# Expert weights split in twelve passes of the attention loop and kept in DRAM as high and low halves; the last image's attention in another order

### What is the reference?

```python
h = edges(gray(x))                                   # Scharr filters, 256 tokens of 256 per image
xn = rms_norm(layernorm(h))                          # 16 heads of 64, window of 64 keys
q, k, v = split(xn @ w_qkv.T)
h = h + softmax(mask(rope(q) @ rope(k).T)) @ v @ w_out.T
x = layernorm(h)                                     # 16 experts
w = softmax(where(mask(normed(x) @ normed(sim) - sigmoid(gates)) > 0, gated, -inf))
q, k, v = (einsum('ne,neh->nh', w, einsum('nc,ech->neh', x, p)) for p in (q_proj, k_proj, v_proj))
o = softmax(q @ k.T / sqrt(128)) @ v                 # one head of 128, per image
h = h + einsum('enh,ehc->nc', einsum('ne,nh->enh', w, o), o_proj)
```

### What was edited?

In each of the twelve passes of the attention loop, a piece of 128 x 1024 of the expert weights is loaded into the spare tile `wo_raw`, split in place by ScalarE and VectorE, and stored in a DRAM tensor `split` (128 x 2 x 12288). Each expert is later loaded from it in one DMA, both halves at once, straight into `me`: experts 3, 4, 5 during the attention of image 14, then 0, 1, 2, 6, 7, then 8, 9, and 10 to 15 after the last output projection's product. The splits of the experts by ScalarE and VectorE behind the loop are gone; the four chunks of `w_moe_out` are still split there. The router's constants are loaded before the last move of rotated queries and keys. In the last image's attention all engines have a new order; the router of the first image runs before its end, and the last group's output projection comes after the second expert step.

```diff
+        PIECE, PIECES = 1024, 12
+        split = nc.dram_tensor("split", [P, 2, EXPERTS * CT * EXPERT_COLS], F32).ap()
+        piece_parts = wo_raw[:, :, :].rearrange("p a c -> p (a c)").rearrange("p (h c) -> p h c", h=2)
+        piece_high, piece_low = piece_parts[:, 0, :], piece_parts[:, 1, :]
...
+        FREE_EXPERTS, NEXT_EXPERTS, MOVED_EXPERTS, LAST_EXPERTS = (3, 4, 5), (0, 1, 2, 6, 7), (8, 9), range(10, EXPERTS)
...
+        def load_expert(eng, e):
+            cols = slice(e * CT * EXPERT_COLS, (e + 1) * CT * EXPERT_COLS)
+            eng.dma_start(me[:, e, :, :, :].bitcast(F32).rearrange("p h a c -> p h (a c)"), split[:, :, cols])\
+                .then_inc(me_loaded[e], 16)
...
+            def load_piece(n):
+                sp.wait_ge(wo_lo_ready, PAIRS // 2)
+                sp.wait_ge(spare_free, 16 * n)
+                sp.dma_start(piece_low[:, :], w_moe.rearrange("p e a c -> p (e a c)")[:, bass.ds((n - 1) * PIECE, PIECE)]).then_inc(piece_loaded, 16)
+
+            def store_piece(n):
+                sp.wait_ge(piece_low_done, n)
+                sp.dma_start(split[:, :, bass.ds((n - 1) * PIECE, PIECE)], piece_parts).then_inc(spare_free, 16)
+
             def body(n, edges, load):
                 for g in range(GROUPS):
+                    in_loop = not isinstance(n, int)
...
+                    if isinstance(n, int) and n == IMAGES - 2 and g == GROUPS - 1:
+                        load_constants()
                     move_rotated(n + 1, g)
                     move_values(n + 1, g)
+                    if in_loop and g == 0:
+                        load_piece(n)
+                    if in_loop and g == GROUPS - 1:
+                        store_piece(n)
             bodies_a(sp, body, lambda n: None)
-
-
-            sp.wait_ge(v_done, GROUPS * IMAGES)
+            sp.wait_ge(rope_mul, 2 * GROUPS * IMAGES)
             sp.wait_ge(rope_add, 2 * GROUPS * IMAGES)
+            for e in NEXT_EXPERTS:
+                load_expert(sp, e)
             for g in range(GROUPS):
                 sp.wait_ge(moved[g], 16 * MOVES * IMAGES)
-            sp.dma_start(sim_t[:, :, :], sim.rearrange("(a p) e -> p a e", p=P)).then_inc(m_const_loaded, 16)
...
+            for e in MOVED_EXPERTS:
+                load_expert(sp, e)
+            sp.wait_ge(out_done, IMAGES)
+            for e in LAST_EXPERTS:
+                load_expert(sp, e)
...
+            def piece_split_high(n):
+                act.wait_ge(piece_loaded, 16 * n)
+                nc.scalar.activation(piece_high.bitcast(F32R), piece_low, ACT.Copy).then_inc(piece_high_done, 1)
...
+                    if isinstance(n, int) and n == IMAGES - 2 and g < len(FREE_EXPERTS):
...
+                        load_expert(act, FREE_EXPERTS[g])
                     if g:
                         split_o(n, g - 1)
                         values(n + 1, g - 1)
+                        if g == 2 and not isinstance(n, int):
+                            piece_split_high(n)
...
             def last_body(n):                                    # VectorE
...
-                    if 3 <= p:
-                        low_part(dve, 2 * (p - 3))
-                        low_part(dve, 2 * (p - 3) + 1)
...
+                for step in range(3):
+                    m_statistics(dve, 0, step)
+                dve.wait_ge(m_const_loaded, 48)
+                nc.vector.tensor_tensor(sim_sq[:, :, :], sim_t[:, :, :], sim_t[:, :, :], ALU.mult)\
+                    .then_inc(sim_squared, 1)
+                split_o(n - 1, GROUPS - 1)
+                masks(2)
...
+                masks(3)
+                m_layer_norm(dve, 0, 0)
+                inverse_total(n, 2)
+                masks(4)
+                residual(dve, n - 1)
+                inverse_total(n, 3)
...
+                inverse_total(n, 7)
+                split_o(n, 2)
+                for piece in range(5, 11):
+                    router(dve, 0, piece)
                 m_split_x_low(dve, 0, 0)
                 m_split_x_low(dve, 0, 1)
                 split_o(n, GROUPS - 1)
-                dve.wait_ge(setup_step, 2)
-                for piece in range(6):
-                    router(dve, 0, piece)
-                residual(n)
...
             def body(n, edges, load):                            # VectorE
...
+                    if g == GROUPS - 1 and not isinstance(n, int):
+                        dve.wait_ge(piece_high_done, n)
+                        nc.vector.tensor_tensor(piece_low.bitcast(F32R), piece_low, piece_high,
+                                                ALU.subtract).then_inc(piece_low_done, 1)
...
             def last_body(n):                                    # TensorE
...
+                scores_ready(n, 1)
+                attend(n - 1, GROUPS - 1)
+                scores(n, 1)
+                transpose_p(n, 0)
...
+                scores_ready(n, 2)
+                scores(n, 2)
+                transpose_p(n, 1)
+                project_out(pe, n - 1, GROUPS - 1)
+                attend(n, 0)
+                pe.wait_ge(sim_summed, 1)
+                m_transpose_x(pe, 0)
+                transpose_p(n, 2)
+                scores_ready(n, 3)
+                scores(n, 3)
+                transpose_p(n, 3)
+                project_out(pe, n, 0)
+                attend(n, 1)
+                transpose_p(n, 4)
                 logits(pe, 0)
-                project_out(n, GROUPS - 1)
+                transpose_p(n, 5)
+                project_out(pe, n, 1)
+                attend(n, 2)
+                transpose_p(n, 6)
+                transpose_p(n, 7)
+                project_out(pe, n, 2)
+                attend(n, 3)
...
                 if isinstance(m, int) and m == 0 and t == 0:
-                    pe.wait_ge(m_lo_ready, e + 1)
+                    pe.wait_ge(me_loaded[e], 16)
...
                 expert_step(0, k)
+                if k == 1:
+                    project_out(pe, IMAGES - 1, GROUPS - 1)
```

More of the change, by code:

```diff
@@ L180, in build @@
         w_lo_ready = sem("w_lo_ready")
-        wo_loaded = sem("wo_loaded")
+        spare_free = sem("spare_free")
+        piece_loaded = sem("piece_loaded")
+        piece_high_done = sem("piece_high_done")
+        piece_low_done = sem("piece_low_done")
+        me_loaded = [sem(f"me_loaded{e}") for e in range(EXPERTS)]
         wo_hi_ready = sem("wo_hi_ready")
@@ L283, in build @@
         mo_t_lo = b_("mo_t_lo", [P, ROWS], F32R)
+        part = b_("part", [P, TT, EXPERT_COLS])
+        qkv = b_("qkv", [P, TT, EXPERT_COLS])
         me = b_("me", [P, EXPERTS, 2, CT, EXPERT_COLS], F32R)
@@ L389, in build @@
         summed = sem("summed")
[L391 to L404, removed]
-        def m_chunk(n):
[L408 to L414, removed]
+        def m_chunk(n):
+            return (w_moe_out[:, 4 * n:4 * n + 4, :], raw[:, n % M_SLOTS, :].rearrange("p (a c) -> p a c", a=4),
+                    mo_hi[:, 4 * n:4 * n + 4, :], mo_lo[:, 4 * n:4 * n + 4, :])
         def load_m_chunk(sp, n):
-            positive(sp, m_hi_ready, m_split_before(n))
-            positive(sp, m_lo_ready, m_split_before(n))
+            if n >= M_SLOTS:
+                sp.wait_ge(m_hi_ready, n - M_SLOTS + 1)
+                sp.wait_ge(m_lo_ready, n - M_SLOTS + 1)
             src, slot, _, _ = m_chunk(n)
-            sp.dma_start(slot, src).then_inc(m_raw_loaded[m_slot_of[n]], 16)
+            sp.dma_start(slot, src).then_inc(m_raw_loaded[n % M_SLOTS], 16)
         def m_rstd_root(pool, f):
@@ L442, in m_statistics @@
             if step == 0:
+                if isinstance(f, int) and f == 0:
+                    dve.wait_ge(v_done, GROUPS * IMAGES)
                 for t in range(TT):
@@ L483, in evacuate_x, with first_evacuate_x @@
                                  ACT.Copy).then_inc(m_x_done, 1)
+        def first_evacuate_x(dve):
+            dve.wait_ge(m_xt_done, 1)
+            nc.vector.tensor_copy(m_x[:, :, :], turn_bank[:, :].rearrange("p (a c) -> p a c", a=CT))\
+                .then_inc(m_x_done, 1)
         def m_split_x_high(act, f, t):
@@ L672, in load_first_stack, with project_out, residual @@
                         .then_inc(stack_loaded if t else upper_loaded, 16)
+        def project_out(pe, n, g):
+            pe.wait_ge(o_lo_done, GROUPS * n + g + 1)
+            if isinstance(n, int) and n == 0:
+                pe.wait_ge(wo_lo_ready, g + 1)
+            if g == 0:
+                positive(pe, resid_done, n)
+            for pair in range(2):
+                for t in range(TT):
+                    for s, w in ((o_hi, wo_hi), (o_hi, wo_lo), (o_lo, wo_hi)):
+                        first = g == 0 and pair == 0 and t == 0 and w is wo_hi and s is o_hi
+                        last = nc.tensor.matmul(out_bank[:, t * COLS:(t + 1) * COLS],
+                                                s[:, pair, t * P:(t + 1) * P], w[:, 2 * g + pair, :],
+                                                start=first, stop=(g == GROUPS - 1 and pair == 1),
```

(142 more changed lines are left out.)

52 lines of the change are left out of this document (11 added, 41 removed).

### Where does the old version spend its time?

The page is one execution under the profiler, slowest core; times in us unless marked ns, Lnnn a source line. Parts: engine busy times, 40 slices in busy tenths (PEclk is TensorE's granted clock), DMA queues, the critical chain, the costliest instruction groups (busy, mean ns, idle before and its releaser), DMA issues.

```text
span 1449.2 us, 34282 instructions
## 1 busy us (share of the span) xinstructions
PE 1403.1 (97%) x11796; PEld 1306.7 (90%) x11796; DVE 1136.7 (78%) x2684; ACT 471.7 (33%) x1578; POOL 407.9 (28%) x386
## 2 busy tenths in 40 slices
PE   4899999999999999979999999999999999999998
PEld 3699999999999999969999999999999999999996
DVE  5578887778777777777888778887888788778867
ACT  3465655665556665663200110011001100110003
POOL 2545555555555555541000000000000000000004
PEclk9899999999999999987999999999999999999999
DMA  7855554445455554343000000000000000000000
GB/s 203 189 124 125 112 118 115 113 117 117 118 118 126 119 126 104 76 142 100 30 8 1 7 7 7 0 7 7 7 0 7 7 7 0 7 7 7 0 8 16
DMA packets 90633, 91.00 MB, mean 63 GB/s; under 512 B 13016, under 2 KB 85979, under 8 KB 90587
## 3 DMA queue, kind: packets, MB, share of 16 engines
q1 hardware_dynamic: 75651, 73.00, 20.7%
q10 hardware_dynamic: 13752, 13.73, 4.0%
q0 software_dynamic: 1184, 3.68, 0.7%
HBM read 39.99 MB, written 8.43 MB: 33 GB/s over the span
## 4 chain that ended last, share of the span: by engine, by line
PE 93%; DVE 2%; DMA 2%; issue 1%; POOL 1%; SPq 1%; ACT 0%; ACTq 0%; DVEq 0%; POOLq 0%
PE bank L1819 36%; PE bank L1307 19%; PE bank L1864 11%; PE bank L1404 6%; PE bank L1386 5%; PE bank L1358 4%; PE bank L1367 4%; PE bank L1280 2%; PE bank L1852 1%; PE bank L1837 1%; PE bank L1882 1%; PE bank L514 1%; DMA stack<-padded 1%; PE bank L504 1%; PE bank L1829 0%
## 5 line engine op out<-in xcount | busy, mean ns | idle before, releaser
L1819 PE MATMUL bank<-me,mx_hi 128*128 128x384 f32 x2048 | 532.6, 341 | 0.0
L1819 PEld LDWEIGHTS bank<-me,mx_hi 128*128 128x128 f32 x2048 | 370.1, 188 | 19.7 <-DVE part L1650 0.4
L1650 DVE SCALAR_TENSOR_TENSOR part<-bank,share,part 128x384 f32<-128x384 f32 x448 | 275.9, 617 | 115.9 <-PE bank L1819 101.4
L1819 PE MATMUL bank<-me,mx_lo 128*128 128x384 f32 x1024 | 345.0, 337 | 0.0
L781 POOL TENSOR_TENSOR rotated<-own_part,other_part 128x512 f32<-128x512 f32 x128 | 163.6, 1299 | 256.1 <-DVE other_part L1085 161.0
L883 ACT ACTIVATE prob<-masked,neg_max 128x128 f32<-128x128 f32 x512 | 198.0, 391 | 5.0 <-DVE neg_max L1099 4.8
L1819 PEld LDWEIGHTS bank<-me,mx_lo 128*128 128x128 f32 x1024 | 192.5, 188 | 0.0
L1693 DVE SCALAR_TENSOR_TENSOR out_part<-bank,share_n,out_part 128x256 f32<-128x256 f32 x392 | 169.7, 477 | 11.5 <-PE bank L1864 7.2
L1532 POOL TENSOR_TENSOR work<-out_part 128x512 f32<-128x512 f32 x14 | 18.0, 1289 | 526.0 <-DVE out_part L1693 526.0
L1307 PE MATMUL bank<-x_hi,w_hi 128*128 128x256 f32 x512 | 152.4, 298 | 0.0
L786 POOL TENSOR_TENSOR prob<-prob,inv_total 128x512 f32<-128x512 f32 x128 | 139.1, 1100 | 37.4 <-DVE inv_total L1105 37.4
(11 more groups left out here) (198 smaller groups left out, 2764.2 us busy)
## 6 DMA issues: line engine op xcount, KB each, us to landing
qk<-rotated SPq DMA_DIRECT2D x512, 64.0 KB, 2.3
stack<-padded SPq DMA_DIRECT2D x45, 288.0 KB
x_in<-in_x ACTq DMA_DIRECT2D x16, 768.0 KB, 9.6
v_cross<-v SPq DMA_DIRECT2D x128, 64.0 KB, 2.0
padded<-gray SPq DMA_DIRECT2D x15, 258.0 KB, 2.8
out<-work POOLq DMA_DIRECT2D x14, 256.0 KB, 2.6
work<-in_w_moe SPq DMA_DIRECT2D x9, 384.0 KB, 4.0
raw<-in_w_moe SPq DMA_DIRECT2D x7, 384.0 KB, 3.5
```

Source lines behind the costliest of these rows:

```text
L1650: nc.vector.scalar_tensor_tensor(out=(qkv if e == EXPERTS - 1 else part)[:, t, :], in0=src, scalar=by, in1=part[:, t, :], op0=ALU.mult, op ...
L1819: last = nc.tensor.matmul(dst, s[:, ct, t * P:(t + 1) * P], w[:, e, ct, :], start=(n == 0), stop=(n == 3 * CT - 1))
```

### What were the times without the change?

| | before |
|---|---|
| median of 3 runs | 1446.02 us (1445.91 to 1447.19) |
| the profiled execution's own time | 1450.93 us |
| its span | 1449.2 us |
| mean granted TensorE clock | 0.985 |
| TensorE busy | 1403.1 us (97%) |
| VectorE busy | 1136.7 us (78%) |
| ScalarE busy | 471.7 us (33%) |
| GpSimd busy | 407.9 us (28%) |
| DMA | 91.00 MB, 63 GB/s on the mean |
| HBM read, written | 39.99 MB, 8.43 MB |

### What did the forecast say?

TensorE bounds the loop and expert steps, falling short only in the last image's attention. Some 16 us saved there, with 1 us allowed for the loop, led to 1431 us, 8 in 10 between 1424 and 1440 us.

### What happened to the run time?

New time over old: 0.9894, so faster.

The changed kernel takes 1431.69 us (median of 4 runs, 1430.08 to 1432.88), the kernel before 1445.97 us (4 runs, 1445.53 to 1447.19): 14.3 us less, ratio 0.9894, 95% interval 0.9881 to 0.9907.

A forecast was written before the change was run, and what follows sets the result against it.

The forecast's parts named there:

- TensorE bounds the loop and the expert steps: Attention loop and expert steps: TensorE busy 36.00 and 35.63 of 36 us, short of work only in the last image's attention.
- The splits lie in the chain of waits: Last image's attention: taking the expert splits out starts the expert steps near 650 us instead of 667.7 us, some 16 us saved.
- Two splits of 2.55 us ahead of the next score maximum: Last image's attention: two expert splits take 2.55 us of VectorE in the chain of waits before the next score maximum.
- ScalarE's round: Last image's attention: what stays is six exponents of 1.53 us with evacuations between, 16 to 20 us from about 627 us.
- The early router: End of the last image's attention: the router, behind the last residual at 667.73 us, now runs earlier; no separate size given.
- The last projection carried into the expert steps: Start of the expert steps: TensorE carries one output projection of about 1.4 us into them.
- The 22 us lost: 616 to 670 us: 54 us hold about 32 us of full-clock work; 22 us lost, about half idling, half lower clock.
- A clock drop largely avoided: Last image's attention: the drop to a clock of 0.54 is largely avoided because TensorE's gaps shrink; otherwise near 1438 us.
- One split per pass: Attention loop: about 1.3 us each of VectorE and ScalarE per pass, mostly in idle time; 1 us allowed in all.
- The late loads at some 230 GB/s: Behind the loop: 12.6 MB of split experts replace 6.3 MB; at some 230 GB/s the last six land just ahead of their steps.

### Why the prediction's time held, and which of its steps did not

The main cause of the outcome: the splits of the expert weights left the last image's attention, and the new order then took away the places where VectorE waited for the weighted sums with a mask queued behind (8.0 and 6.6 us of such waits in two traces before, 0.6 us after), so that the stretch runs at the pace of ScalarE's exponents. From the scores of the last image's second group of heads to the first expert step the time fell from 41.75 us (40.25 us in a second trace of the kernel before) to 22.88 us; with the splits moved and the old order kept it fell to 31.3 us, so about half of the gain there is each one's; the whole kernel went from 1445.97 to 1431.69 us. That the forecast of 1431 us came within 1 us is in part luck: several terms behind it were off, as follows.

- TensorE bounds the loop and the expert steps, and only the last image's attention between them is short of work: right. The gain lies wholly there; five passes of the loop take 189.5 us before and after.
- The splits lie in the chain of waits, and without them the expert steps start near 650 us, some 16 us saved: the end was right. The steps start at 646.25 us; the traces give 17 to 18.4 us counted from the same mark, the medians 14.3 us (the trace after is of an execution 1.6 us below its median, the traces before of executions above theirs). But the step gave the splits' leaving and the new order one sum, as if either would do. With the splits moved into the loop and the old order kept the kernel took 1439.55 us, 6.0 us less than before. With the new order and the splits left behind the loop it took 1448.69 us, 3.1 us more than before: VectorE then idled up to 3.52 us at a time for weights not yet rounded, with the next mask behind them. With the splits placed so, only the two together give 14.3 us; other placings in the new order were not tried.
- Two splits of 2.55 us ahead of the next score maximum: the row was misread. The two at 649.26 us come behind the last mask (647.85 us), ahead of the router's gate (651.83 us); it is the pair at 643.62 us, 2.64 us long, that stood ahead of that mask.
- What stays is ScalarE's round, six exponents with the evacuations between them, 16 to 20 us from about 627 us on: right. After the change it runs from 627.4 us to the last evacuation's end at 644.5 us, 17.1 us.
- The early router as a part of the gain: over-weighted as far as tested. With the router's constants, square and root moved to the start, on top of the splits in the loop, the stretch fell by 1.2 us (31.3 to 30.1 us); the logits and the router's later pieces were not moved by themselves. What the prediction did not name was larger: VectorE put the mask of the next pair of heads behind the low part of the weighted sums, and stood 7.3 us before those low parts. With only the order of these operations exchanged the stretch fell by another 3.6 us (to 26.6 us, 1434.53 us). The Trainium skill, in "PSUM — Partial Sum Buffer", Engine vs sequencer instructions, says that the queues of ScalarE, VectorE and GpSimd are strict first-in, first-out; the trace agrees: a mask whose scores had ended at 634.9 us started at 637.27 us, behind a subtraction that had waited 2.78 us.
- The last projection carried into the expert steps, about 1.4 us: right in size and more than a move. With it put back ahead of them TensorE waited 1.42 us for the split of the sums, and the span from the mark on was 1.5 us longer.
- The 22 us lost were to be about half idling and half the lower clock: the clock's half was over-sized. It was taken from all of TensorE's busy time at the lower level (10.5 us), but only matmuls in the chain of waits lengthen the stretch, and those took at most 6.6 us more than at full clock in this trace and 4.4 us more in a second one. The second trace had TensorE at its lower level for about 13.6 us instead of 27.6 us, and its stretch was only 1.5 us shorter.
- A clock drop largely avoided: right. The granted clock stayed 1.00 from 616 to 706 us after the change (0.54 from 640 to 670 us before). With the splits gone and the old order kept it was 0.95 over the stretch, so most of the rise came with the splits' leaving.
- One split per pass, about 1.3 us of VectorE, 1 us lost in all: the piece took 1.61 us (the same shape takes 1.21 us where GpSimd is all but idle), and five passes of the loop lost 0.0 us. VectorE's added work came out of its idle time ahead of the reciprocal and of the low part of the sums.
- The late loads at some 230 GB/s, landing just ahead of their steps: mis-sized. The split experts came at about 400 GB/s, and the last six had landed by about 667 us, while the step of the first of these six starts at 669.9 us and that of the last at 680.3 us. The loop was the wrong place to read the rate from: the kernel before loaded its unsplit experts at up to 399 GB/s, near 637 us. The Trainium skill, in "DMA: Bandwidth & Descriptors", Bandwidth, has 341 GB/s for a transfer of 1 MB and 425 GB/s for 16 MB, measured on transfers that GpSimd issues; the trace's 390 to 414 GB/s for loads of 768 KB that SyncE issues in a row lie between.

The last 0.9 us between the old order with masks ahead and the changed kernel with the last projection first (807.42 and 806.54 us from the mark to the end) was not taken apart; the logits and router pieces ahead of the end are what is left in the difference.

### What carries over to other kernels?

When two bound stages meet in a short stretch of dependent work, first move what does not depend on the stretch (here ten weight splits of about 0.9 us on VectorE and as many on ScalarE) into idle time of the bound stage before it, even at the price of a round trip through DRAM and twice the bytes; then look for instructions that are ready but queued behind one that waits. An order made for the lean stretch can be worse than the old one while the extra work is still in it (1448.69 us here against 1445.57 us), so the two are to be tried together. What a low granted clock costs beside an idle TensorE is read from TensorE's pieces of the chain of waits, not from its busy time.

### What did the runs show of the hardware?

The loads of the split experts ran at about 400 GB/s for slice after slice. GB/s in 40 slices from 620 to 690 us, and the issues of that stretch (KB each, median us from issue to landing), after:

```profile
GB/s 112 12 108 58 108 93 112 376 413 391 414 399 400 404 273 18 0 11 263 402 411 411 409 406 390 401 192 9 0 5 0 0 0 206 94 110 187 12 0 0
...
me<-split SPq DMA_DIRECT2D x13, 768.0 KB, 8.9
```

Before the change the loop's transfers, most of them in packets under 2 KB, peaked at 292 GB/s in slices of this length, 1.75 us (300 to 580 us), while the loads of unsplit experts, 384 KB each, reached 399 GB/s in one slice near 637 us. What of this is due to the size of the packets was not tested.

The split of a piece holds GpSimd up. GpSimd's timeline after, in one pass, with a piece split by VectorE from 398.61 to 400.21 us, and the same pair of instructions in the next group of heads, without one:

```profile
398.09 3.02 POOL L836 TENSOR_TENSOR prob<-prob,inv_total 128x512 f32<-128x512 f32 x2
...
409.22 2.04 POOL L836 TENSOR_TENSOR prob<-prob,inv_total 128x512 f32<-128x512 f32 x2
```

Two normalisations take 3.02 us beside the piece's subtraction and 2.04 us alone. The Trainium skill, in "SBUF — State Buffer", Who interferes with whom, says that a VectorE instruction with two inputs in SBUF contends with a GpSimd instruction that reads SBUF; the trace agrees. From 300 to 580 us these normalisations take 71.8 us (60 of them), against 63.9 us (59) before the change, about 1.0 us more for each of the seven pieces. VectorE pays too: the piece takes 1.61 us, while four splits of the same shape at 676 to 697 us, with GpSimd all but idle, take 1.21 us each. In the loop this cost TensorE nothing. Before the change the same overlap lay in the last image's attention, and there in the chain of waits:

```profile
643.62 2.64 DVE L439 TENSOR_TENSOR me<-work,me 128x768 fp32r<-128x768 f32 x2
```

```profile
643.78 1.66 POOL prob L786
645.45 0.14 POOL ones L835
645.59 1.25 POOL m_rstd L424
```

The normalisation took 1.66 us instead of 1.04 us, and the root behind it 1.25 us instead of the 0.71 us that it takes after the change. So the splits cost that stretch more than their own time.
